# Quantised cross-attention and feed-forward on 8 cores: normalised x made by VectorE, rounded h turned behind the second down tile, and a new split of the last rounding and finishes

**Profile.** How to read it: one execution, slowest core, us unless ns; L and a number is a source line. 1 busy time by engine, 2 the same in 40 slices (tenths; PEclk the granted TensorE clock), 3 DMA queues, 4 the chain that set the end, 5 groups by cost and what they waited for, 6 DMA issues and landing times.

```text
span 135.2 us, 2267 instructions; the slowest of 8 cores (132.8 to 135.2 us)
## 1 busy us (share of the span) xinstructions
PE 82.9 (61%) x645; PEld 53.8 (40%) x651; DVE 102.5 (76%) x119; ACT 95.5 (71%) x88; POOL 94.2 (70%) x99
## 2 busy tenths in 40 slices
PE   0501197739453088459945975966990299876780
PEld 0401033204332074333624543534460289765670
DVE  0162701626899999998799799899899999999891
ACT  4303977197689482999899779487555789999940
POOL 4000379479999609999699957989636998887770
PEclk9999999965555557977997797797798556999998
DMA  3899999999999999999999999999999999940004
GB/s 16 213 305 330 342 337 349 335 337 352 366 335 318 364 347 320 349 332 352 356 305 349 349 344 286 251 383 366 323 319 325 332 340 314 331 161 9 2 0 158
DMA packets 6220, 39.21 MB, mean 290 GB/s; under 512 B 832, under 2 KB 1088, under 8 KB 2240
## 3 DMA queue, kind: packets, MB, share of 16 engines
q1 hardware_dynamic: 6208, 39.07, 86.8%
HBM read 38.54 MB, written 0.52 MB: 289 GB/s over the span
## 4 chain that ended last, share of the span: by engine, by line
DMA 30%; DVE 28%; issue 12%; POOL 10%; ACT 7%; SPq 5%; PE 4%; DVEq 1%; POOLq 0%; ACTq 0%
DMA w_slots<-w_gate_up 20%; DVE d_amax L778 11%; DMA w_words<-w_down 11%; POOL w_int L352 5%; DVE w_amax L701 5%; ACT w_words L465 4%; DVE d_part L785 3%; POOL w_slots L366 3%; PE gu L975 2%; SPq L287 2%; PE tp L901 2%; SPq L280 1%; DVE w_slots L817 1%; POOL w_slots L371 1%; DVE wdT L824 1%
## 5 line engine op out<-in xcount | busy, mean ns | idle before, releaser
L465 ACT ACTIVATE w_words<-tp 128x2048 bf16<-128x2048 int8 x21 | 38.7, 1885 | 4.0 <-PE tp L901 4.0
L701 DVE TENSOR_REDUCE w_amax<-w_slots 128x2 f32<-128x2050 f32 x12 | 27.4, 2286 | 15.3 <-DMA w_slots<-w_gate_up 15.3
L352 POOL TENSOR_SCALAR w_int<-w_slots,w_inv 128x1024 int8<-128x1024 f32 x24 | 26.5, 1119 | 2.9 <-DVE w_inv L704 2.6
L901 PE MATMUL tp<-ident,w_int 128*128 128x128 f16 x172 | 17.6, 246 | 11.6 <-POOL w_int L352 11.5
L366 POOL TENSOR_SCALAR w_slots<-w_words,d_inv 128x1536 int8<-128x1536 f32 (+1 forms) x14 | 19.6, 1412 | 3.9 <-DVE d_inv L793 3.6
L465 ACT ACTIVATE wdT<-tp 128x1536 bf16<-128x1536 int8 (+2 forms) x15 | 19.3, 1360 | 2.7 <-PE tp L901 2.7
L901 PEld LDWEIGHTS tp<-ident,w_int 128*128 128x128 f16 x172 | 13.0, 110 | 17.7 <-issue 16.6
L336 POOL TENSOR_SCALAR wdT<-wdT 128x1024 bf16<-128x1024 uint8 x8 | 8.3, 1044 | 16.9 <-ACT wdT L488 16.6
L778 DVE TENSOR_REDUCE d_amax<-w_words 128x1 f32<-128x2753 f32 x6 | 18.1, 3018 | 0.2 <-DMA w_words<-w_down 0.2
L975 PE MATMUL gu<-w_words,qT 128*128 128x512 bf16 x44 | 15.3, 497 | 0.9 <-issue 0.7
L901 PE MATMUL tp<-ident,w_slots 128*128 128x128 f16 (+1 forms) x99 | 9.5, 246 | 8.0 <-POOL w_slots L366 4.8
(11 more groups left out here) (111 smaller groups left out, 135.9 us busy)
## 6 DMA issues: line engine op xcount, KB each, us to landing
w_slots<-w_gate_up SPq DMA_DIRECT2D x12, 1024.0 KB, 21.0
w_words<-w_down SPq DMA_DIRECT2D x6, 1376.0 KB, 19.6
wdT<-w_gate_up SPq DMA_DIRECT2D x5, 1024.0 KB, 24.9
w_words<-ctx SPq DMA_DIRECT2D x4, 1024.0 KB, 15.4
w_words<-w_gate_up SPq DMA_DIRECT2D x4, 1024.0 KB, 25.2
w_words<-w_down SPq DMA_DIRECT2D x2, 688.0 KB, 18.1
w_words<-w_down SPq DMA_DIRECT2D x4, 344.0 KB, 19.2
x_t<-x SPq DMA_DIRECT2D x1, 512.0 KB, 5.6
```

The lines of the kernel that those rows point to most:

```text
L352: pool.tensor_scalar(w_int[0:rows(i), i % WQ, n * D:(n + 1) * D], w_floats(i)[:, n * D:(n + 1) * D], w_inv[0:rows(i), i, n:n + 1], Q_MAX7, ...
L465: nc.scalar.activation(dst, turned(n, blocks, width, dt), ACT.Copy, bias=bias).then_inc(tp_emptied, 1)
L701: nc.vector.tensor_reduce(w_amax[0:rows(i), i, :], with_pads, AX_X, ALU.max, apply_absolute_value=True).then_inc(w_maxed, 1)
L901: last = nc.tensor.transpose(tp[0:cols, n % TPS, b * P:b * P + part], words[:, at:at + cols], ident16[0:part, 0:part])
```

**Timings so far.**

- Time, median of 3 runs: 138.13 us (137.64 to 139.01)
- Profiled execution, its own time: 137.66 us
- Its span on the slowest core: 135.2 us (cores 132.8 to 135.2)
- Busy: VectorE, ScalarE, GpSimd, TensorE: 102.5, 95.5, 94.2, 82.9 us
- HBM read: 38.54 MB, 289 GB/s over the span
- Transfers, busy tenths of 40 slices: 3 and 8 in the first two, 9 in every slice from the third to the 35th, then 4, three 0 and 4 (the stores)
- Chain that ended last: DMA 30%, VectorE 28%, issue 12%, GpSimd 10%, ScalarE 7%

**Computes.**

```python
x = x + matmul(fake_quant(layernorm(x), x1_scale, x1_zp), fake_quant(ctx, x2_scale, x2_zp))
hs = layernorm(x)
t = hs * rsqrt(mean(hs * hs) + 1e-6) * rmsnorm_weight
q, s = quant_act(t)                    # per row: s = max|t| / 127, q = round(t / s)
Wgq, wsg = quant_w(Wg); Wuq, wsu = quant_w(Wu)      # per row of W, the same way
h = silu(q @ Wgq.T * s * wsg.T) * (q @ Wuq.T * s * wsu.T)
q2, s2 = quant_act(h)
Wdq, wsd = quant_w(Wd)
x = x + (q2 @ Wdq.T) * s2 * wsd.T
```

**Change tried.**

- VectorE makes the normalised x, (x - mean) times the weight, in one operation; before, ScalarE subtracted the mean and GpSimd multiplied by the weight.
- The rounded h is turned behind the second down tile, not behind the first.
- The partial maxima of the last two down tiles are written into the padding beside the tile, and the maximum of the last part reads them too; the small reductions over the parts are gone.
- VectorE rounds all three parts of the last tile; GpSimd no longer has one. ScalarE and GpSimd finish the second group of columns as they did the first, and VectorE finishes the third alone. The stores go in the order 0, 1, 2.
- All engines' orders are changed in many places.

```diff
@@ -132,6 +131,10 @@
         d_stage = [w_words[:, j * DP:j * DP + I] for j in range(KD)]
         d_padded = [w_words[:, j * DP:j * DP + I + 1] for j in range(KD)]
         d_pad = [w_words[:, j * DP + I:j * DP + I + 1] for j in range(KD)]
+        def d_part(j, n):
+            return w_words[:, j * DP + I + 1 + n:j * DP + I + 2 + n]
         early = wdT[:, :, :].rearrange("p i d -> p (i d)").bitcast(F32)
         late = CTX_CHUNK * KD * BANK
         late_slots = w_words[:, late:late + KS // 2 * SLOT].rearrange("p (s w) -> p s w", s=KS // 2)
...
@@ -236,7 +237,7 @@
         parts = [(0, -(-IB // 2)), (-(-IB // 2), IB)]
         last_parts = [(0, 5), (5, 8), (8, IB)]
         assert max(b1 - b0 for b0, b1 in parts + last_parts) * P <= 2 * BANK
-        Q2_AFTER = 0
+        Q2_AFTER = 1
         turns = [("a",)] + [("w", i) for i in range(W_BEFORE_Q)] + [("q",)]
         turns += [("w", i) for i in range(W_BEFORE_Q, IT)]
         for j in range(KD):
...
@@ -310,7 +311,7 @@
                     for n in range(4):
                         cols = slice(n * I // 4, (n + 1) * I // 4)
                         sp.dma_start(d_stage[j][:, cols], src[:, cols]).then_inc(d_last_in[n], 16)
-            for n, s, value in ((1, y_made, 1), (0, y0_made, 1), (2, y_made, 2)):
+            for n, s, value in ((0, y0_made, 1), (1, y0_made, 2), (2, y_made, 1)):
                 j0, j1 = d_groups[n]
                 sp.wait_ge(s, value)
                 sp.dma_start(out_d[:, j0 * P:j1 * P], y_buf[:, j0 * P:j1 * P]).then_inc(out_stored, 16)
...
@@ -329,7 +330,6 @@
             for slots in (w_slots, early_slots, late_slots):
                 for col in (PAD - 1, PAD + 2 * D):
                     pool.memset(slots[:, :, col:col + 1], SCALE_MIN * Q_MAX7).then_inc(pads_set, 1)
-            pool.memset(d_part[:, :, :], SCALE_MIN * Q_MAX7).then_inc(parts_set, 1)
 
             def finish_ctx(k):
                 pool.wait_ge(c_rounded, k + 1)
...
@@ -337,7 +337,7 @@
                     .then_inc(c_made, 1)
 
             def set_d_pad(j):
-                pool.wait_ge(up_mm, last_chunk_in(j * DP + I + 1) + 1)
+                pool.wait_ge(up_mm, last_chunk_in((j + 1) * DP) + 1)
                 pool.memset(d_pad[j], SCALE_MIN * Q_MAX7).then_inc(d_padded_set, 1)
 
             def round_w(i):
...
@@ -376,39 +376,27 @@
                 pool.wait_ge(col_made, 1)
                 pool.tensor_tensor(x_t[:, :], x_t[:, :], col_term, ALU.add).then_inc(col_added, 1)
 
-            def weigh_norm():
-                pool.wait_ge(rms_made, 1)
-                pool.wait_ge(centred, 1)
-                pool.tensor_tensor(yw[:, :], yw[:, :], rms_b, ALU.mult).then_inc(yw_made, 1)
-
-            def round_last(g):
-                pool.wait_ge(d_coef, KD)
-                pool.wait_ge(tp_filled, turn_no["d", LAST - 2, len(parts) - 1] + 1)
-                pool.tensor_scalar(d_int[:, LAST % 2, last_cols(g)], d_stage[LAST][:, last_cols(g)], d_inv[:, LAST:KD], Q_MAX7,
-                                   ALU.mult, ALU.mult).then_inc(d_last_rounded[g], 1)
-
-            def finish_first():
-                cols = slice(d_groups[0][0] * P, d_groups[0][1] * P)
-                pool.wait_ge(y0_copied, 1)
+            def finish_y(n):
+                cols = slice(d_groups[n][0] * P, d_groups[n][1] * P)
+                pool.wait_ge(y0_copied, n + 1)
                 pool.wait_ge(row_read, row_no["d", 1] + 1)
                 pool.tensor_tensor(y_buf[:, cols], y_buf[:, cols], d_rows[:, cols], ALU.mult).then_inc(y0_scaled, 1)
-                pool.wait_ge(y0_scaled, 1)
+                pool.wait_ge(y0_scaled, n + 1)
                 pool.tensor_tensor(y_buf[:, cols], y_buf[:, cols], x_t[:, cols], ALU.add).then_inc(y0_made, 1)
 
             finish_ctx(0)
+            round_w(0)
             finish_ctx(1)
             finish_ctx(2)
-            round_w(0)
             finish_ctx(3)
             finish_ctx(4)
             finish_ctx(5)
+            round_w(1)
             finish_ctx(6)
             finish_ctx(7)
-            round_w(1)
             add_col()
             round_w(2)
             round_w(3)
-            weigh_norm()
             round_w(4)
             round_w(5)
             round_w(6)
...
@@ -417,35 +405,37 @@
             round_w(9)
             round_w(10)
             round_w(11)
-            weigh_silu(0)
             round_w(12)
             round_w(13)
+            weigh_silu(0)
             round_w(14)
+            round_w(15)
             weigh_silu(1)
-            round_w(15)
             round_w(16)
             round_w(17)
-            round_w(18)
-            weigh_silu(2)
             set_d_pad(0)
             set_d_pad(1)
             set_d_pad(2)
             set_d_pad(3)
+            round_w(18)
...
+            round_d(0, 1)
             weigh_silu(4)
+            set_d_pad(5)
+            set_d_pad(6)
+            set_d_pad(7)
             weigh_silu(5)
-            round_d(0, 1)
             round_d(1, 0)
+            round_d(1, 1)
             round_h(0)
-            round_d(1, 1)
-            set_d_pad(4)
             round_d(2, 0)
             round_d(2, 1)
-            set_d_pad(5)
             round_d(3, 0)
             round_d(3, 1)
             round_d(4, 0)
@@ -454,8 +444,8 @@
             round_d(5, 1)
             round_d(6, 0)
             round_d(6, 1)
-            round_last(1)
-            finish_first()
+            finish_y(0)
+            finish_y(1)
 
         @block.scalar
         def _(act):
...
@@ -522,9 +512,9 @@
                 j0, j1 = row_groups[n]
                 read_rows(("d", n), d_rows[:, j0 * P:j1 * P])
 
-            def copy_first():
-                cols = slice(d_groups[0][0] * P, d_groups[0][1] * P)
-                act.wait_ge(down_mm, d_groups[0][1])
+            def copy_y(n):
+                cols = slice(d_groups[n][0] * P, d_groups[n][1] * P)
+                act.wait_ge(down_mm, d_groups[n][1])
                 nc.scalar.activation(y_buf[:, cols], y_flat[:, cols], ACT.Copy, scale=s2[:, 0:1]).then_inc(y0_copied, 1)
 
             def empty_last(g):
...
@@ -549,7 +539,6 @@
 
             def square():
                 act.wait_ge(ln2_mean, 1)
-                nc.scalar.activation(yw[:, :], x_t[:, :], ACT.Identity, bias=less_mean2[:, 0:1]).then_inc(centred, 1)
                 nc.scalar.activation(squares, x_t[:, :], ACT.Square, bias=less_mean2[:, 0:1],
                                      accum_out=norm2[:, 0:1]).then_inc(ln2_squared, 1)
                 act.wait_ge(ln2_squared, 1)
...
-            round_ctx(0)
             round_ctx(1)
             round_ctx(2)
             round_ctx(3)
             round_ctx(4)
             round_ctx(5)
+            add_row_term()
+            empty_w(0)
             round_ctx(6)
             round_ctx(7)
-            add_row_term()
             make_col_term()
-            empty_w(0)
             empty_w(1)
+            read_gate_rows(0)
+            empty_w(2)
             square()
-            empty_w(2)
-            read_gate_rows(0)
             empty_w(3)
             round_q()
+            empty_q()
             read_up_rows(0)
-            empty_q()
             empty_w(4)
+            empty_w(5)
             read_gate_rows(1)
-            empty_w(5)
...
+            empty_d(1, 0)
+            empty_d(1, 1)
             empty_q2(0)
             empty_q2(1)
-            empty_d(1, 0)
-            empty_d(1, 1)
             empty_d(2, 0)
             empty_d(2, 1)
             empty_d(3, 0)
             read_d_rows(0)
             empty_d(3, 1)
             empty_d(4, 0)
+            empty_d(4, 1)
             read_d_rows(1)
-            empty_d(4, 1)
             empty_d(5, 0)
-            copy_first()
             empty_d(5, 1)
+            copy_y(0)
             empty_d(6, 0)
             empty_d(6, 1)
+            empty_last(1)
+            copy_y(1)
+            empty_last(2)
             read_d_rows(2)
-            empty_last(1)
-            empty_last(2)
 
         @block.vector
         def _(dve):
...
@@ -755,6 +745,12 @@
                 dve.wait_ge(x1_made, 1)
                 nc.vector.tensor_scalar(less_mean2[:, :], sum2[:, :], -1.0 / D, None, ALU.mult).then_inc(ln2_mean, 1)
 
+            def normalise():
+                dve.wait_ge(ln2_mean, 1)
+                dve.wait_ge(rms_made, 1)
+                nc.vector.scalar_tensor_tensor(out=yw[:, :], in0=x_t[:, :], scalar=less_mean2[:, 0:1], in1=rms_b,
+                                               op0=ALU.add, op1=ALU.mult).then_inc(yw_made, 1)
             def normalise_max():
                 dve.wait_ge(yw_made, 1)
                 nc.vector.tensor_reduce(norm2[:, 2:3], yw[:, :], AX_X, ALU.max, apply_absolute_value=True).then_inc(q_step, 1)
...
@@ -779,14 +775,17 @@
                                         apply_absolute_value=True).then_inc(d_clamped, 1)
 
             def d_max_parts(j, landed, maxed):
+                dve.wait_ge(d_padded_set, j + 1)
```

(151 more changed lines are left out.)

**After the run.** The kernel now needs 1.0% more time.

The change makes the kernel slower: 139.38 us (median of 16 runs, 138.62 to 140.91) against 137.91 us for the kernel before (median of 16 runs beside them, 137.09 to 139.59). The ratio is 1.0105, 95% interval 1.0079 to 1.0132. The profiled execution took 139.75 us, with spans of 134.0 to 138.1 us over the cores. A ratio leaves out executions in which half of the chip ran slow, and the medians of the times do not.

A forecast was written before the change was run, and what follows sets the result against it. Where the change acts late, VectorE was taken to bound the kernel. From 138.13 us, 0.3 us for the tail and 0.3 us for the gate work came off, giving 137.5 us, range 136.2 to 139.0 us.

The forecast's parts named there:

- the price of that rounding: Tail: the middle rounding given to VectorE takes about 0.75 us, by columns from the two that took 1.97 us.
- the 0.2 us that TensorE was to gain: Tail: TensorE gains perhaps 0.2 us from a part of the last tile that is ready sooner.
- Off VectorE was not off the path: Tail: VectorE loses the first finish, which filled 1.5 us; of the 1.5 us about 0.3 us reaches the end.
- the copy and TensorE, not VectorE, set the last finish: Tail: the copy ends no earlier, near 130.0 us; TensorE's last 22 matmuls ended 0.17 us before the last finish.
- Maxima beside the tile: Last down tiles: removing two small reductions of 0.16 us each and what stands around them, counted as 0.5 us.
- Gate work moved ahead: Gate work moved ahead may save about 0.3 us of the 0.53 us that VectorE idles at 97.59 us.
- Normalisation: VectorE gains a pass of about 1.2 us, a maximum moves from 42.50 to about 43.7 us; nothing counted at the end.
- The strongest way to a slower end: Later projection delays the roundings that free ring slots; loads lose up to 1.2 us before 93 us; time 139.3 us.

**Why the prediction was wrong.**

The forecast was 137.5 us, a gain of 0.6 us; the measured change is +1.05%, about 1.5 us slower, and 139.38 us lies above the range that was given, 136.2 to 139.0 us.

**The main cause** is the new tail, the work behind the inverse of the last down tile. With the whole old tail put back into the changed kernel it took 137.87 us, a ratio of 0.998 (0.994 to 1.002), so the rest of the change costs nothing by itself that can be measured. Two things in the new tail cost the time, one behind the other.

The first is the middle rounding of the last tile on VectorE. There it runs beside GpSimd's finish of the first columns and takes 1.62 us for 768 columns; with only GpSimd's work held back until the roundings were done it took 0.61 us. TensorE waits 1.10 us for it, and on six of the eight cores its clock fell in or behind that wait. The last store had been issued 6.9 us after the last inverse before the change, and 9.0 to 10.2 us after it on these six cores. With only this rounding back on GpSimd the kernel took 138.68 us, and its ratio to the kernel before measured beside it was 1.0035 instead of 1.0105, so about 1.0 us of the loss goes with it.

The second, told below, is the finish that left VectorE. Without the late rounding it sets the end, 7.67 us after the inverse on all eight cores, and the step from 138.68 to 137.87 us, measured side by side, goes with it: about 0.8 us. The 95% intervals of these two kernels touch (1.000 to 1.007 and 0.994 to 1.002), so the division of the loss is rough; the two parts add up to more than the loss because the kernel with the old tail came out slightly below the old one. Apart from the clock the late rounding shows no price of its own: with the new tail alone on the old kernel the last finish came 6.18 us after the last inverse instead of 5.21 on every core, the clock stayed up, and the last store had been issued after 7.71 us, about where the finishes alone put it. That kernel took 138.81 us against 138.31 (ratio 1.0043, 1.0008 to 1.0078).

**The step that failed** is the price of that rounding, put at 0.75 us and scaled by columns from two roundings that took 1.97 us together; with it failed the 0.2 us that TensorE was to gain, since its turn of the middle part began 2.9 to 4.0 us after the inverse instead of 2.08. The two roundings in that row were not free either. In the old kernel GpSimd rounded its part at the same time:

```profile
L817 DVE TENSOR_SCALAR w_slots<-w_words,d_inv x2: 906/1026/1146, 126.6 to 127.4; 128x1280 int8<-128x1280 f32 x1, 128x704 int8<-128x704 f32 x1
```

```profile
126.61 1.54 POOL L387 TENSOR_SCALAR w_slots<-w_words,d_inv 128x768 int8<-128x768 f32 x1 [0.94 <-DVE d_inv L793]
...
128.12 1.54 POOL L394 TENSOR_TENSOR yw<-yw,w_rows 128x512 f32<-128x512 f32 x1
...
128.30 0.33 PE L901 MATMUL tp<-ident,w_slots 128*128 128x128 f16 x3 [0.25 <-POOL w_slots L387]
```

VectorE's 704 columns took 1.15 us there and 0.58 us with GpSimd still. GpSimd's 768 columns took 1.54 us, where its roundings of 1,024 columns of the weight tiles took 1.12 us. The row was a price of two engines in each other's way, and the change made it worse: GpSimd, freed of its rounding, began its two-input passes 0.5 us before to 0.5 us after the inverse instead of 1.9 us after it, right beside VectorE's roundings. The following lines of the changed kernel show it:

```profile
125.97 1.27 POOL L383 TENSOR_TENSOR yw<-yw,w_rows 128x512 f32<-128x512 f32 x1 [0.84 <-ACT yw L518]
127.38 1.66 POOL L385 TENSOR_TENSOR yw<-yw,x_t 128x512 f32<-128x512 f32 x1
128.07 0.44 PE L900 MATMUL tp<-ident,w_slots 128*128 128x128 f16 x5 [1.45 <-DVE w_slots L816]
...
129.61 0.33 PE L900 MATMUL tp<-ident,w_slots 128*128 128x128 f16 x3 [1.10 <-DVE w_slots L816]
```

These are of core 3, whose roundings start at 125.96 us. There both of GpSimd's passes fall on the roundings: the first rounding takes 1.97 us instead of the 0.89 us with GpSimd still, and TensorE turns its part 0.8 us after the end of the first pass; the middle one follows 0.57 us after the end of the second pass (129.04 us). On three of the eight cores TensorE so waits 1.34 to 1.45 us for the first part, instead of 0.38 us in the old kernel, and then 1.10 us for the middle one. The Trainium skill, page "SBUF — State Buffer", section "SBUF: two separate sides", says that VectorE in a mode that uses both ports and GpSimd take a shared pair of ports as an exclusive lock for the whole instruction. No trace shows the mode of an instruction, but the times agree: a rounding that began during a pass of GpSimd, or within 0.02 us of its start, ended 0.4 to 0.7 us after the pass. On core 2, where the first rounding began before GpSimd's pass, it was the pass that grew, from 1.27 to 1.85 us.

**Missed altogether: the granted clock.** On six of the eight cores of the profiled execution TensorE's clock fell from 2.4 to 1.2 GHz in or behind the idle 1.10 us. The stretch from the last inverse to the last finish was 5.21 us before on all cores; after, it was 6.25 us on the two cores whose clock stayed up and 7.6 to 8.75 us on the six. On five of these 12 matmuls took 1.43 to 1.49 us instead of 0.83; on the sixth the clock fell just behind the 12. From the start of the middle turn to the last finish it is 3.13 us on the two cores whose clock stayed up, as in the old kernel, and 4.4 to 4.8 us on these five, so the clock cost 1.3 to 1.6 us (5.4 us on the sixth, whose third rounding was late as well). On the three cores where the whole stretch is over 8.6 us, the rest is the first rounding, which was late as well. Without the idle stretch no core fell: in three kernels with the same middle as the changed one, with the middle rounding back on GpSimd, with GpSimd's finish held back, and with the whole tail put back, the clock stayed at 1.00 up to the last finish on all 24 cores. With the idle stretch but the middle of the old kernel no core fell either (8 of 8 at 1.00). So in these traces, one execution each, it took both, and what in the middle decides it stays open. Turning h behind the first tile again left 4 of 8 cores with a low clock. The Trainium skill, page "TensorE: Matmul & The Clock Gate", part 1, says that the clock follows how busy TensorE has been of late; the falls here agree in that they begin in or behind the idle stretch.

**Off VectorE was not off the path.** The forecast let the second group's finish vanish from VectorE for nothing; that term was put at nothing and cost about 0.8 us. The finish went to ScalarE and GpSimd, where it ends last: with the middle rounding back on GpSimd and the new finishes kept, GpSimd finished 6.4 us after the last inverse, the third store was issued behind the second, the issue ended 7.67 us after the inverse instead of 6.88, and the kernel took 138.68 us where the old tail took 137.87. The forecast did say that the copy and TensorE, not VectorE, set the last finish, and that held: the last finish waited 1.4 to 3.0 us for TensorE.

**Maxima beside the tile:** 0.5 us was counted, 0.13 came. From the inverse behind the sixth tile to the last inverse it is 7.35 us before (118.87 to 126.22) and 7.22 us after (119.96 to 127.18), on the slowest cores. The small reductions of 0.16 us and the waits of 0.18 us ahead of them went, but the maximum of the last part now reads the others' results and starts only behind them: the four maxima of the last tile took 3.20 us before and take 3.39 us after (123.68 to 127.07).

**Gate work moved ahead:** 0.3 us was counted, none came. VectorE's wait before that gate product is 0.63 us after and 0.53 before on the slowest cores, and at most 0.80 before and 0.16 to 1.17 us after over all of them. VectorE enters the first down tile's maximum later (92.6 against 91.8 us, means of 8 cores), one reason being that a maximum of 1.22 us took the place of the gate product of 0.69 us between the last weight tile and that maximum.

**Normalisation:** VectorE's pass was put at 1.2 us; it took 1.34 to 2.23 us over the cores, and the maximum behind it moved from 42.50 to 45.22 us on the slowest cores, not to 43.7. That it costs nothing at the end was right as far as it can be measured: the kernel with the whole middle of the change and the old tail is at 0.998 of the old one. The strongest way to a slower end that the forecast named, through late loads, is not what made the loss: the last down load landed at 121.4 us instead of 121.0 (means of 8 cores). The last inverse did come 0.4 to 1.1 us later in the traces with the changed middle than in the old kernel's one, but with the old tail this didn't show in the time.

**What to carry to other kernels.**

Before a pass is moved from GpSimd to VectorE, look in the timeline at what GpSimd will do in its place: VectorE's float32-to-int8 roundings wait for GpSimd's passes to end, so a price by columns from a row where both engines were busy says nothing of the new place, and one run with the neighbour held back gives the true price. In the last microseconds count the wait of TensorE that a late part makes, and read the granted clock core by core: here a fallen clock cost 1.3 to 1.6 us behind an idle stretch of 1.1 us. Work that leaves the bounding engine must also end in time elsewhere: follow it to its store, and compare kernels at the last store and not at the last finish, since two limits can stand there one behind the other.

**What was not expected of the hardware.**

- VectorE's rounding of 768 columns of float32 to int8 took 0.61 us with GpSimd still and 1.62 us when GpSimd added two 512-column float32 arrays; its rounding of 704 columns took 0.58 us with GpSimd still and 1.15 us beside a rounding of GpSimd; the addition took 1.27 us in the old kernel and 1.66 us where it met the roundings.
- VectorE's addition of 256 columns took 0.42 us by itself and 0.88 to 0.93 us beside GpSimd's addition; its two-input normalisation of 1,024 columns took 1.34 to 2.23 us over the 8 cores.
- After the same idle 1.10 us TensorE's clock fell on 6, 5 and 4 of 8 cores in three kernels and on none of 8 in a fourth, which had another order of work before.
